# Second cross attention's keys, mask and values: GpSimd's large operations to other engines, and split keys read back in 8 transfers of 56 rows

## Chip, cores and metric

The kernel runs on the 8 cores of one Trainium2 chip, with no traffic between cores: each batch element is computed by four cores, which repeat the shared part of the work and each finish 32 of the 128 output columns. The metric is the device time in microseconds (us) of the slowest core. Lower is better. VectorE, ScalarE, GpSimd, TensorE and SyncE stand in the profile as DVE, ACT, POOL, PE and SP.

## What is computed

Six sublayers on a stream `x` of 2 x 128 x 128 with a context of 2 x 2048 x 128, all in float32: a cross attention, a linear attention with decay, a mixture of experts, a second cross attention with 16 heads of 8 columns, a causal self attention, and a soft mixture of experts. The change is in the second cross attention:

```python
q = _split_heads(query @ wq_k + wq_b, H)      # H = 16 heads, dh = 8
k = _split_heads(key_in @ wk_k + wk_b, H)     # key_in = value = the context
v = _split_heads(value @ wv_k + wv_b, H)
logits = jnp.einsum('bhqd,bhkd->bhqk', q, k) / jnp.sqrt(jnp.asarray(dh, q.dtype))
neg = (1.0 - mask.astype(q.dtype)) * -1000000000.0
attn = jax.nn.softmax(logits + neg[:, None, :, :], axis=-1) * group_prob[:, None, :, :]
out = jnp.einsum('bhqk,bhkd->bhqd', attn, v)
```

## The kernel before

Everything of one core stays in SBUF, and the order of work is written out by hand, engine by engine, with semaphores between them. Each engine runs its own list in order, so a wait holds all that stands behind it. All DMA transfers are issued by SP, in one list.

**Keys.** While the first cross attention still runs, TensorE projects the keys of all 2048 context rows into PSUM (`project_keys`, L909 to L911). VectorE adds the bias into `k_full` (`bias_keys`, L597 to L600), ScalarE rounds to bfloat16 (`first_part`, L380 to L382), VectorE subtracts that (`without_first`, L608 to L611), ScalarE rounds the rest (`second_part`, L384 to L386), and GpSimd writes what is left as a third bfloat16 part (`third_part`, L320 to L322), each for two halves of 1024 columns. SP stores the three parts of a half to HBM (`k_dram`, L256 to L260) and, once all six stores have landed, reads them back so that each head's 8 rows lie in the partitions where a matmul contracts over them (L262 to L268).

A score is the sum of six products of a query part and a key part (`PRODUCTS`, L29). Each product takes 8 partitions, so a tile of scores contracts over 48 rows (`ROWS`); the two halves of the context are two tiles, at partitions 0 and 64. The key rows of the products are runs of parts 0 to 2, 0 to 1 and 0 (`KEY_RUNS`), so three transfers of 24, 16 and 8 rows fill a tile. They are issued first for heads 0 to 3 (8 KB a row, semaphore `keys_in0`), then for heads 4 to 15 (24 KB a row, `keys_in1`): 12 transfers, 576 KB being the largest. Behind them on SP stand the weights of the last sublayer: `wu`, `wd`, `bd` and `wg` (L272 to L279), 4.7 MB. After the last scores two transfers of 1 MB each (`in_bgu`, L283) repeat a bias over partitions 0 to 63 and then 64 to 127.

**Scores.** `scores` (L1010 to L1029) waits for `keys_in0` at head 0 and for `keys_in1` at head 4. TensorE's list runs three heads ahead: the scores of head i + 3 stand among the transposes of head i (`transpose_quarter`, L1049) and the products with values (`weigh_values`, L1065).

**Mask and values.** GpSimd turns the integer mask into an added float (L327 to L330), and adds the value bias to `v` in SBUF (L332 to L336) after ScalarE has copied the projected values there (`copy_values`, L388 to L391). TensorE projects the values in four groups (`project_values`, L953 to L960), two ahead of the linear attention and two ahead of the mixture of experts.

**The stream.** Between these the three small sublayers run as chains of short operations. Each begins with a normalisation (`normalise`, L529 to L538), whose inverse root is GpSimd's (`inverse_root`, L300 to L302), so GpSimd's list alternates between small roots and large operations.

Of the kernel before, what the change touches and what calls it, by code (L numbers as in the profile page):

```python
# [28 lines left out]
PRODUCTS = ((0, 0), (0, 1), (0, 2), (1, 0), (1, 1), (2, 0))  # L29
KEY_RUNS = ((0, 3), (3, 2), (5, 1))  # L30
# [56 lines left out]
kp_psum kp_biased kp_first kp_left kp_second k_parts k_saved keys_in0 keys_in1 vp_psum v_copied v_ready  # L87
# [31 lines left out]
def build(nc, a, out, k_dram):  # L119
    with ExitStack() as ctx:  # L120
# [120 lines left out]
        def _(sp):  # L241
# [20 lines left out]
            for n, heads in enumerate((slice(0, FIRST_HEADS), slice(FIRST_HEADS, HEADS))):  # L262
                for tile in range(2):
                    for product, count in KEY_RUNS:
                        row = TILE * tile + DH * product
                        sp.dma_start(keys[row:row + DH * count, heads, :],  # L266
                                     k_dram[tile, 0:count, :, heads].rearrange("p d h t -> (p d) h t"))\
                          .then_inc(s[f"keys_in{n}"], 16)  # L268
# [22 lines left out]
        def _(pool):  # L291
# [28 lines left out]
            def third_part(half):  # L320
                pool.wait_ge(s["kp_second"], half + 1)
                pool.tensor_tensor(part(2, half), k_full[:, half, :], part(1, half), ALU.subtract).then_inc(s["k_parts"], 1)  # L322

            third_part(0)
            inverse_root(1)
            third_part(1)
            inverse_root(2)  # L327
            pool.wait_ge(s["mask1_in"], 16)
            pool.tensor_scalar(mask1[:, :], mask1[:, :].bitcast(I32), -MASKED, MASKED, ALU.mult, ALU.add)\
                .then_inc(s["mask1_ready"], 1)  # L330
            inverse_root(3)
            for half in range(2):  # L332
                pool.wait_ge(s["v_copied"], 2 * half + 2)
                rows = v[:, half * 8:half * 8 + 8, :]
                pool.tensor_tensor(rows, rows, w["wv1_b_rows"].unsqueeze(1).to_broadcast([128, 8, D]), ALU.add)\
                    .then_inc(s["v_ready"], 1)  # L336
# [22 lines left out]
        def _(act):  # L359
# [20 lines left out]
            def first_part(half):  # L380
                act.wait_ge(s["kp_biased"], half + 1)
                act.activation(part(0, half), k_full[:, half, :], ACT.Copy).then_inc(s["kp_first"], 1)  # L382
# [24 lines left out]
            copy_values(1)  # L407
            copy_values(2)
# [107 lines left out]
        def _(dve):  # L516
# [80 lines left out]
            def bias_keys(half):  # L597

                dve.wait_ge(s["kp_psum"], 2 * half + 2)
                dve.tensor_scalar(k_full[:, half, :], wide(half), w["wk1_b"], None, ALU.add).then_inc(s["kp_biased"], 1)  # L600

            bias_keys(0)
# [3 lines left out]
            bias_keys(1)  # L606

            def without_first(half):  # L608

                dve.wait_ge(s["kp_first"], half + 1)  # L610
                dve.tensor_tensor(k_full[:, half, :], k_full[:, half, :], part(0, half), ALU.subtract).then_inc(s["kp_left"], 1)  # L611

            without_first(0)
            without_first(1)
            dve.wait_ge(s["s0_exp"], 4)
            link(dve.tensor_reduce(den0, den0_parts, AX_X, ALU.add))
            step(dve.reciprocal(rinv0, den0))

# [5 lines left out]

            dve.wait_ge(s["o0_psum"], 1)
            dve.tensor_copy(t1[:, :], ps[:, 6, 0:N]).then_inc(s["o0_ready"], 1)

# [244 lines left out]
        def _(pe):  # L872
# [80 lines left out]
            def project_values(q):  # L953

                if q % 2 == 0:
                    pe.wait_ge(s["kp_biased"], q // 2 + 1)
                for n in range(4):
                    t = (4 * q + n) * 128
                    ins = mm(ps[:, q, n * 128:(n + 1) * 128], ctx_t[:, t:t + 128], w["wv1"], start=True, stop=True)
# [52 lines left out]
            def scores(i, half):  # L1012

                if half == 0:
                    if i == 0:
                        pe.wait_ge(s["keys_in0"], 16 * 2 * len(KEY_RUNS))
# [305 lines left out]
```

## Time and profile before

| | us |
|---|---|
| device time, median of 3 runs | 178.96 (178.69 to 178.97) |
| span of the profiled execution, slowest core (core 3) | 176.9 |
| spans of the 8 cores in it | 173.6 to 176.9 |
| PE busy | 151.2 (85%) |
| DVE busy | 120.0 (68%) |
| ACT busy | 88.1 (50%) |
| POOL busy | 61.8 (35%) |

The span runs from the first to the last instruction of core 3. The profile gives no device time of its own execution beside the span; the runs' median is 2.1 us above the span, and that stands for what lies around it. Windows and start times below are us from the span's start, on core 3.

### The profile page before, as it was taken

How to read it: one execution, taken by the hardware profiler on the slowest of the kernel's cores; microseconds unless marked ns; L12 is line 12 of the kernel's file. 1: busy time of each engine (PE TensorE's matmuls, PEld its weight loads, DVE VectorE, ACT ScalarE, POOL GpSimd, SP SyncE). 2: the span in 40 equal slices, each digit the busy share in tenths (PEclk: the TensorE clock that was granted, in tenths of full speed). 3: DMA queues.
4: the chain of work that ended last, by engine and by line, in shares of the span. 5: the costliest groups of instructions: out<-in, count | busy, mean ns of one | idle time of the engine just before them, and what ended most of it. 6: DMA issues, size and time to landing. Idle time of an engine off the chain costs nothing.

```text
span 176.9 us, 3013 instructions; the slowest of 8 cores (173.6 to 176.9 us)
## 1 busy us (share of the span) xinstructions
PE 151.2 (85%) x1142; PEld 105.0 (59%) x1142; DVE 120.0 (68%) x267; ACT 88.1 (50%) x146; POOL 61.8 (35%) x65
## 2 busy tenths in 40 slices
PE   7799893679679994069999999999999986999994
PEld 7653782567567782046566565656667865545564
DVE  1348799486777459008989898998953435698761
ACT  2420991117303677026888888868951210574330
POOL 5200036150463017217667655576667101000000
PEclk9999999579975569557999999999999999699996
DMA  4999997749998989897200000000498000000000
GB/s 66 308 276 372 330 335 224 228 82 150 143 98 113 107 94 118 90 394 317 126 0 4 2 0 4 0 0 6 115 196 167 0 0 4 0 0 0 6 2 4
DMA packets 3823, 19.81 MB, mean 112 GB/s; under 512 B 672, under 2 KB 928, under 8 KB 2848
## 3 DMA queue, kind: packets, MB, share of 16 engines
q1 hardware_dynamic: 3808, 19.61, 49.1%
q8 instruction: 9, 0.15, 0.4%
q14 instruction: 6, 0.05, 0.1%
HBM read 18.02 MB, written 1.59 MB: 111 GB/s over the span
## 4 chain that ended last, share of the span: by engine, by line
PE 53%; DMA 28%; issue 6%; DVE 5%; SPq 4%; POOL 2%; ACT 1%; POOLq 0%; DVEq 0%
DMA keys_space<-k_dram 19%; PE ps L1049 18%; PE ps L1065 10%; DMA early<-in_mask 6%; PE ps L1028 5%; PE ps L1182 4%; SPq L266 3%; DMA k_dram<-saved 2%; PE ps L932 2%; PE ps L1075 2%; PE ps L1164 2%; PE ps L1209 2%; PE ps L1202 2%; PE ps L1191 2%; PE ps L1159 1%
## 5 line engine op out<-in xcount | busy, mean ns | idle before, releaser
L346 POOL TENSOR_TENSOR weighted<-pc,g_t 128x512 f32<-128x512 f32 x31 | 39.6, 1282 | 37.5 <-ACT pc L437 36.8
L1049 PE MATMUL ps<-start,lg 128*128 128x128 f32 x256 | 37.4, 293 | 0.0
L1049 PEld LDWEIGHTS ps<-start,lg 128*128 128x128 f32 x256 | 29.7, 149 | 8.4 <-issue 7.3
L428 ACT ACTIVATE lg<-lg,cols 128x2048 f32<-128x2048 f32 x16 | 32.0, 1998 | 3.5 <-DVE cols L723 3.5
L735 DVE TENSOR_TENSOR weighted<-ps,g_t 128x512 f32<-128x512 f32 x33 | 22.5, 690 | 7.5 <-PE ps L1049 6.3
L437 ACT ACTIVATE pc<-ps 128x512 f32<-128x512 f32 x31 | 18.3, 592 | 17.7 <-PE ps L1049 17.6
L723 DVE CUSTOM_DVE_ANT_1 lg<-ps,mask 128x1024 f32<-128x1024 f32 x16 | 19.5, 1217 | 10.7 <-PE ps L1049 8.1
L723 DVE CUSTOM_DVE_ANT_1 lg<-ps,mask,cols 128x1024 f32<-128x1024 f32 x16 | 20.4, 1276 | 1.6 <-PE ps L1028 1.3
L883 PE MATMUL ps<-ones 128*128 128x128 f32 x120 | 20.5, 331 | 1.0 <-POOL ones L304 1.0
L1028 PE MATMUL ps<-keys_space,queries 48*128 48x512 bf16 x64 | 13.6, 428 | 8.3 <-DMA keys_space<-k_dram 8.3
L883 PEld LDWEIGHTS ps<-ones 128*128 128x128 f32 x120 | 18.8, 240 | 2.3 <-issue 1.4
L1065 PE MATMUL ps<-weighted,v 128*32 128x256 f32 x256 | 19.7, 391 | 0.0
L1028 PEld LDWEIGHTS ps<-keys_space,queries 48*128 48x128 bf16 x64 | 3.0, 94 | 19.5 <-issue 10.2
L302 POOL TENSOR_TENSOR rstd<-ve,minus_half 128x1 f32<-128x1 f32 x6 | 3.3, 544 | 25.8 <-DVE ve L534 25.8
L322 POOL TENSOR_TENSOR saved<-early,saved 128x1024 bf16<-128x1024 f32 x2 | 4.2, 2122 | 17.4 <-ACT saved L386 17.4
L878 PE MATMUL ps<-start,xn 128*128 128x128 f32 x6 | 2.3, 378 | 8.7 <-DVE xn L538 8.7
L1065 PEld LDWEIGHTS ps<-weighted,v 128*32 128x32 f32 x256 | 5.5, 109 | 4.8 <-issue 4.0
L538 DVE TENSOR_SCALAR xn<-x,mv,rstd 128x128 f32<-128x128 f32 x5 | 7.2, 1440 | 1.5 <-POOL rstd L302 1.3
L423 ACT ACTIVATE queries<-ps 128x512 bf16<-128x512 f32 (+2 forms) x5 | 2.6, 510 | 10.5 <-PE ps L1008 10.5
L373 ACT ACTIVATE lg<-lg,cols 128x512 f32<-128x512 f32 x4 | 3.2, 804 | 7.3 <-DVE cols L592 7.3
L878 PEld LDWEIGHTS ps<-start,xn 128*128 128x128 f32 x6 | 0.9, 154 | 9.8 <-DVE xn L538 9.8
L501 ACT ACTIVATE weighted<-ps 128x256 f32<-128x256 f32 x8 | 3.1, 382 | 5.9 <-PE ps L1191 5.9
(230 smaller groups left out, 237.3 us busy)
## 6 DMA issues: line engine op xcount, KB each, us to landing
early<-in_wu SPq DMA_DIRECT2D x1, 2048.0 KB, 38.4
context<-in_wg SPq DMA_DIRECT2D x1, 2048.0 KB, 43.9
keys_space<-in_bgu SPq DMA_DIRECT2D x2, 1024.0 KB, 10.4
k_dram<-saved SPq DMA_DIRECT2D x6, 256.0 KB, 3.9
keys_space<-k_dram SPq DMA_DIRECT2D x2, 576.0 KB
context<-in_ctx_t SPq DMA_DIRECT2D x2, 512.0 KB, 8.0
early<-in_mask SPq DMA_DIRECT2D x2, 512.0 KB, 9.3
context<-in_ctx_r SPq DMA_DIRECT2D x1, 1024.0 KB, 12.6
```

Of the source, the lines that this page charges most:

```text
L266: sp.dma_start(keys[row:row + DH * count, heads, :], k_dram[tile, 0:count, :, heads].rearrange("p d h t -> (p d) h t"))\
L346: pool.tensor_tensor(weights[i // 2 % 2][:, 4 * q:4 * q + 4, i % 2, :], pc[:, n % COPIES, :].rearrange("p (c n) -> p c n", c=4), g_t[:, 4 ...
L428: act.activation(ring[i % 3], ring[i % 3], ACT.Exp, bias=mn[:, 2 * (i % 3) + 1:2 * (i % 3) + 2], scale=-1.0, accum_out=den1[:, i:i + 1]).t ...
L437: act.activation(pc[:, n % COPIES, :], ps[:, QUARTER_BANKS[i][q], :], ACT.Copy).then_inc(s["pt_copied"], 1)
L538: dve.tensor_scalar(xn[:, :], xin, mv[:, 0:1], rstd[:, :], ALU.subtract, ALU.mult).then_inc(s["xn_ready"], 1)
L723: dve.tensor_tensor_reduce(ring[i % 3].rearrange(quarters, r=2, f=2)[:, half], ps[:, 2 * half:2 * half + 2, :], mask1.rearrange(quarters, ...
L735: dve.tensor_tensor(weights[i // 2 % 2][:, 4 * q:4 * q + 4, i % 2, :], ps[:, QUARTER_BANKS[i][q], :].rearrange("p (c n) -> p c n", c=4), g ...
L883: mm(ps[:, bank, 0:128], ones[:, :], ones[:, :], start=True, stop=True)
L1028: ins = mm(ps[:, 2 * half + tile, :], queries[rows, i, :], keys[rows, i, half * 512:(half + 1) * 512], start=True, stop=True)
L1049: ins = tp(ps[:, bank, n * 128:(n + 1) * 128], ring[i % 3][:, c * 128:(c + 1) * 128], ident)
L1065: ins = mm(ps[32 * j:32 * j + 32, VALUE_BANKS[g], 0:256], v[:, c, 32 * (i // 4):32 * (i // 4) + 32], weights[g % 2][:, c, :, :].rearrange( ...
L1182: ins = mm(ps[64 * j:64 * j + 64, bank + p % 2, 0:F1], slots_t[:, 2 * p + j, :], weight[:, 2 * p + j, :], start=True, stop=True)
```

## The change

It does five things. (1) The bias of the keys is no longer added by an operation of its own: ScalarE's first rounding reads PSUM and adds it, and VectorE's subtraction reads PSUM and adds it again. (2) The third key part is VectorE's. (3) The mask is converted by ScalarE, between two copies of values. (4) The value bias is added by TensorE, as a matmul of a row of ones with the bias row ahead of each group of values, and GpSimd's two additions go. (5) A seventh product (key part 1 with query part 2) is added, and the products are ordered so that a tile's key rows are part 2 and then parts 0 and 1 three times over. One transfer of 48 rows reads parts 0 and 1 three times (a source with an outer step of 0 and a count of 3), another of 8 rows reads part 2: 8 transfers in place of 12, 56 rows a tile in place of 48.

```diff
-PRODUCTS = ((0, 0), (0, 1), (0, 2), (1, 0), (1, 1), (2, 0))
-KEY_RUNS = ((0, 3), (3, 2), (5, 1))
+PRODUCTS = ((0, 2), (0, 0), (0, 1), (1, 0), (1, 1), (2, 0), (2, 1))
+KEY_COPIES = 3
...
                 for tile in range(2):
-                    for product, count in KEY_RUNS:
-                        row = TILE * tile + DH * product
-                        sp.dma_start(keys[row:row + DH * count, heads, :],
-                                     k_dram[tile, 0:count, :, heads].rearrange("p d h t -> (p d) h t"))\
-                          .then_inc(s[f"keys_in{n}"], 16)
+                    row = TILE * tile
+                    sp.dma_start(keys[row + DH:row + ROWS, heads, :],
+                                 k_dram[tile, 0:2, :, heads].rearrange("p d h t -> (p d) h t").unsqueeze(0)
+                                 .to_broadcast([KEY_COPIES, 2 * DH, heads.stop - heads.start, HALF]))\
+                      .then_inc(s[f"keys_in{n}"], 16)
+                    sp.dma_start(keys[row:row + DH, heads, :], k_dram[tile, 2, :, heads]).then_inc(s[f"keys_in{n}"], 16)
...
@@ gpsimd
-            third_part(0)
             inverse_root(1)
-            third_part(1)
             inverse_root(2)
-            pool.wait_ge(s["mask1_in"], 16)
-            pool.tensor_scalar(mask1[:, :], mask1[:, :].bitcast(I32), -MASKED, MASKED, ALU.mult, ALU.add)\
-                .then_inc(s["mask1_ready"], 1)
             inverse_root(3)
-            for half in range(2):
-                pool.wait_ge(s["v_copied"], 2 * half + 2)
-                rows = v[:, half * 8:half * 8 + 8, :]
-                pool.tensor_tensor(rows, rows, w["wv1_b_rows"].unsqueeze(1).to_broadcast([128, 8, D]), ALU.add)\
-                    .then_inc(s["v_ready"], 1)
...
@@ scalar
             def first_part(half):
-                act.wait_ge(s["kp_biased"], half + 1)
-                act.activation(part(0, half), k_full[:, half, :], ACT.Copy).then_inc(s["kp_first"], 1)
+                act.wait_ge(s["kp_psum"], 2 * half + 2)
+                act.activation(part(0, half), wide(half), ACT.Identity, bias=w["wk1_b"]).then_inc(s["kp_first"], 1)
...
             copy_values(1)
+            act.wait_ge(s["mask1_in"], 16)
+            act.activation(mask1[:, :], mask1[:, :].bitcast(I32), ACT.Copy, scale=-MASKED, bias=MASKED).then_inc(s["mask1_ready"], 1)
             copy_values(2)
...
@@ vector
+            def without_first(half):
+
+                dve.wait_ge(s["kp_first"], half + 1)
+                dve.scalar_tensor_tensor(out=k_full[:, half, :], in0=wide(half), scalar=w["wk1_b"], in1=part(0, half),
+                                         op0=ALU.add, op1=ALU.subtract).then_inc(s["kp_left"], 1)
+
+            def third_part(half):
+
+                dve.wait_ge(s["kp_second"], half + 1)
+                dve.tensor_tensor(part(2, half), k_full[:, half, :], part(1, half), ALU.subtract).then_inc(s["k_parts"], 1)
...
@@ tensor, project_values
                 if q % 2 == 0:
-                    pe.wait_ge(s["kp_biased"], q // 2 + 1)
+                    pe.wait_ge(s["kp_left"], q // 2 + 1)
+                if q == 0:
+                    pe.wait_ge(s["third_in"], 16)
+                mm(ps[:, q, :], ones[0:1, :], w["wv1_b_rows"][0:1, :].unsqueeze(1).to_broadcast([1, 4, 128]), start=True, stop=False)
                 for n in range(4):
                     t = (4 * q + n) * 128
-                    ins = mm(ps[:, q, n * 128:(n + 1) * 128], ctx_t[:, t:t + 128], w["wv1"], start=True, stop=True)
+                    ins = mm(ps[:, q, n * 128:(n + 1) * 128], ctx_t[:, t:t + 128], w["wv1"], start=False, stop=(n == 3))
...
@@ tensor, scores and weigh_values
-                        pe.wait_ge(s["keys_in0"], 16 * 2 * len(KEY_RUNS))
+                        pe.wait_ge(s["keys_in0"], 16 * 4)
...
-                        pe.wait_ge(s["keys_in1"], 16 * 2 * len(KEY_RUNS))
+                        pe.wait_ge(s["keys_in1"], 16 * 4)
...
-                    pe.wait_ge(s["v_ready"], 2)
+                    pe.wait_ge(s["v_copied"], 4)
```

SP's list at the key transfers, before, from the stores to `k_dram` to the first tile of heads 4 to 15 (a row gives the line, the destination and source, and the shape of the destination: rows x elements of 2 bytes):

```order
L260 DMA k_dram<-saved 16x8x1024 x6
L266 DMA keys_space<-k_dram 24x4096
L266 DMA keys_space<-k_dram 16x4096
L266 DMA keys_space<-k_dram 8x4096
L266 DMA keys_space<-k_dram 24x4096
L266 DMA keys_space<-k_dram 16x4096
L266 DMA keys_space<-k_dram 8x4096
L266 DMA keys_space<-k_dram 24x12288
L266 DMA keys_space<-k_dram 16x12288
L266 DMA keys_space<-k_dram 8x12288
```

The same place now, to the first of the weights behind it:

```order
L260 DMA k_dram<-saved 16x8x1024 x6
L265 DMA keys_space<-k_dram 48x1x4096
L269 DMA keys_space<-k_dram 8x4096
L265 DMA keys_space<-k_dram 48x1x4096
L269 DMA keys_space<-k_dram 8x4096
L265 DMA keys_space<-k_dram 48x1x12288
L269 DMA keys_space<-k_dram 8x12288
L265 DMA keys_space<-k_dram 48x1x12288
L269 DMA keys_space<-k_dram 8x12288
L273 DMA early<-in_wu 128x4096
```

A tile's three transfers became two, and nothing else moved on SP.

VectorE's list from the first cross attention's last scores to its output, before (L600 adds the keys' bias, L605 copies transposed weights, L611 subtracts the first part, L626 copies the attention's output `t1`, L629 begins the sum that becomes `x[1]`, L633):

```order
L600 TENSOR_SCALAR early<-ps,first 128x1024
L605 COPY weighted<-ps 128x512 x2
L600 TENSOR_SCALAR early<-ps,first 128x1024
L611 TENSOR_TENSOR early<-early,saved 128x1024 x2
L616 TENSOR_REDUCE cols<-cols 128x1
L617 RECIPROCAL cols<-cols 128x1
L626 COPY t<-ps 128x128
L629 TENSOR_TENSOR xb<-start,first 128x128
L630 TENSOR_TENSOR xb<-xb,folds 128x128
L633 SCALAR_TENSOR_TENSOR x<-ps,cols,xb 128x128
```

And now (L589 subtracts the first part from PSUM, L595 writes the third part, L614 is the copy of `t1`):

```order
L599 COPY weighted<-ps 128x512 x2
L601 TENSOR_REDUCE cols<-cols 128x1
L602 RECIPROCAL cols<-cols 128x1
L589 SCALAR_TENSOR_TENSOR early<-ps,first,saved 128x1024 x2
L595 TENSOR_TENSOR saved<-early,saved 128x1024
L614 COPY t<-ps 128x128
L595 TENSOR_TENSOR saved<-early,saved 128x1024
L618 TENSOR_TENSOR xb<-start,first 128x128
L619 TENSOR_TENSOR xb<-xb,folds 128x128
L622 SCALAR_TENSOR_TENSOR x<-ps,cols,xb 128x128
```

Four operations over 1024 columns before and four now, but one of the third parts stands ahead of the copy of `t1`, and the other behind it.

## Rows read from the trace of the kernel before

**Rows 1.** The page: share of the chain that ended last, by line

```profile
DMA keys_space<-k_dram 19%; PE ps L1049 18%; PE ps L1065 10%; DMA early<-in_mask 6%; PE ps L1028 5%; PE ps L1182 4%; SPq L266 3%; DMA k_dram<-saved 2%; PE ps L932 2%; PE ps L1075 2%; PE ps L1164 2%; PE ps L1209 2%; PE ps L1202 2%; PE ps L1191 2%; PE ps L1159 1%
```

**Rows 2.** The chain in order of time: start us, us, what

```profile
29.56 2.10 POOL saved L322
...
32.86 4.21 DMA k_dram<-saved
37.09 0.39 SPq L266
...
42.29 34.27 DMA keys_space<-k_dram
76.61 0.61 PE ps L1028
```

**Rows 3.** PE's timeline about head 4: start us, us, operation, idle before it

```profile
76.61 0.61 PE L1028 MATMUL ps<-keys_space,queries 48*128 48x512 bf16 x2 [8.25 <-DMA keys_space<-k_dram]
```

**Rows 4.** The page: DMA packets of the whole span, by size

```profile
DMA packets 3823, 19.81 MB, mean 112 GB/s; under 512 B 672, under 2 KB 928, under 8 KB 2848
```

**Rows 5.** Windows: us, busy by engine, PEclk, DMA share of 16 engines, GB/s

```profile
54.00:66.00 12.00, 12.00 (x80) 9.32 (x78) 6.50 (x10) 7.02 (x10) 1.77 (x2) 0.56 0.92 102
66.00:76.60 10.60, 2.34 (x17) 1.15 (x14) 5.00 (x10) 3.49 (x5) 4.67 (x4) 0.76 0.95 134
76.60:80.00 3.40, 3.39 (x14) 2.19 (x15) 0.74 (x1) 1.45 (x3) 1.03 (x1) 0.50 0.99 417
128.00:132.00 4.00, 4.00 (x43) 2.61 (x44) 2.10 (x4) 2.45 (x5) 2.09 (x3) 1.00 1.01 213
```

**Rows 6.** DMA view of 120 to 140 us: packets; queue: packets, MB, share

```profile
DMA packets 163, 2.14 MB, mean 107 GB/s; under 512 B 32, under 2 KB 32, under 8 KB 32
q1 hardware_dynamic: 160, 2.10, 48.8%
```

**Rows 7.** The page: DMA issues, KB each, us from issue to landing

```profile
start<-in_start SPq DMA_DIRECT2D x1, 128.0 KB, 2.3
```

**Rows 8.** Timeline, all engines, 20 to 50 us: GpSimd's large operations and VectorE beside them

```profile
20.98 1.27 DVE L600 TENSOR_SCALAR early<-ps,first 128x1024 f32<-128x1024 f32 x1
...
22.17 2.43 DVE L611 TENSOR_TENSOR early<-early,saved 128x1024 f32<-128x1024 f32 x2
...
24.02 1.99 ACT L386 ACTIVATE saved<-early 128x1024 bf16<-128x1024 f32 x2
...
25.14 2.13 POOL L322 TENSOR_TENSOR saved<-early,saved 128x1024 bf16<-128x1024 f32 x1 [17.39 <-ACT saved L386]
25.28 2.13 DVE L629 TENSOR_TENSOR xb<-start,first 128x128 f32<-128x128 f32 x1
...
27.45 0.29 DVE L630 TENSOR_TENSOR xb<-xb,folds 128x128 f32<-128x128 f32 x1
...
29.59 2.13 DVE L538 TENSOR_SCALAR xn<-x,mv,rstd 128x128 f32<-128x128 f32 x1
...
36.80 2.02 DVE L538 TENSOR_SCALAR xn<-x,mv,rstd 128x128 f32<-128x128 f32 x1
...
47.03 2.35 DVE L538 TENSOR_SCALAR xn<-x,mv,rstd 128x128 f32<-128x128 f32 x1
```

**Rows 9.** The same timeline: comparable operations, values and the first scores

```profile
6.72 0.33 DVE L538 TENSOR_SCALAR xn<-start,mv,rstd 128x128 f32<-128x128 f32 x1
...
18.87 1.02 PE L911 MATMUL ps<-context,first 128*128 128x512 f32 x2
...
25.97 1.95 PE L959 MATMUL ps<-second,context 128*128 128x128 f32 x16
...
36.77 0.60 ACT L390 ACTIVATE v<-ps 128x512 f32<-128x512 f32 x1 [2.10 <-PE ps L959]
...
54.12 1.04 PE L1028 MATMUL ps<-keys_space,queries 48*128 48x512 bf16 x4
```

**Rows 10.** The page: ScalarE's operation over 2048 columns

```profile
L428 ACT ACTIVATE lg<-lg,cols 128x2048 f32<-128x2048 f32 x16 | 32.0, 1998 | 3.5 <-DVE cols L723 3.5
```

More of the change, by code:

```diff
@@ L86 @@
 mask1_ready s0_psum s0_masked s0_args s0_exp pt0_psum pt0_ready pt0_late o0_psum o0_ready y0_psum
-kp_psum kp_biased kp_first kp_left kp_second k_parts k_saved keys_in0 keys_in1 vp_psum v_copied v_ready
+kp_psum kp_first kp_left kp_second k_parts k_saved keys_in0 keys_in1 vp_psum v_copied
 decay_exp decay_one decay_log rw_psum rw_ready v0_psum v0_ready st_psum sm_ready ro_psum
@@ L318, in _ @@
                         .then_inc(s["spread_ready"], 1)
-            def third_part(half):
-                pool.wait_ge(s["kp_second"], half + 1)
-                pool.tensor_tensor(part(2, half), k_full[:, half, :], part(1, half), ALU.subtract).then_inc(s["k_parts"], 1)
-            third_part(0)
             inverse_root(1)
-            third_part(1)
             inverse_root(2)
-            pool.wait_ge(s["mask1_in"], 16)
-            pool.tensor_scalar(mask1[:, :], mask1[:, :].bitcast(I32), -MASKED, MASKED, ALU.mult, ALU.add)\
-                .then_inc(s["mask1_ready"], 1)
             inverse_root(3)
-            for half in range(2):
-                pool.wait_ge(s["v_copied"], 2 * half + 2)
-                rows = v[:, half * 8:half * 8 + 8, :]
-                pool.tensor_tensor(rows, rows, w["wv1_b_rows"].unsqueeze(1).to_broadcast([128, 8, D]), ALU.add)\
-                    .then_inc(s["v_ready"], 1)
             pool.wait_ge(s["se_var"], 1)
@@ L595, in _ @@
             dve.tensor_scalar(lgam, lgam, -1.0, None, ALU.mult).then_inc(s["decay_one"], 1)
[L597 to L602, printed above, removed]
+            def without_first(half):
[5 more added lines that the diff above has]
+                dve.tensor_tensor(part(2, half), k_full[:, half, :], part(1, half), ALU.subtract).then_inc(s["k_parts"], 1)
             for q in range(2):
@@ L605, in _ @@
                 dve.tensor_copy(p0_t[:, q * 512:(q + 1) * 512], ps[:, P0_BANKS[q], :]).then_inc(s["pt0_ready"], 1)
[L606 to L614, printed above, removed]
             dve.wait_ge(s["s0_exp"], 4)
@@ L617, in _ @@
             step(dve.reciprocal(rinv0, den0))
+            without_first(0)
+            without_first(1)
             def embedding_statistics(*tiles):
@@ L623, in embedding_statistics @@
                     step(dve.bn_stats(se_stats[:, t, :], se[:, t, :]))
+            third_part(0)
             dve.wait_ge(s["o0_psum"], 1)
             dve.tensor_copy(t1[:, :], ps[:, 6, 0:N]).then_inc(s["o0_ready"], 1)
+            third_part(1)
             dve.wait_ge(s["fold_ready"], 3)
```

## The prediction, as it was put on record

> **What bounds the kernel now.** I read the page's chain first, then that chain in order of time, then TensorE's timeline where it stops, then the DMA views. The chain's largest line is no engine's: it is the read-back of the keys, 19% of the span, ahead of each line of TensorE [rows 1]. In order of time it reads: GpSimd's second third part ends at 31.66 us, the last store lands at 37.07, the first key transfer is issued at 37.09, the last lands at 76.56, and TensorE's scores of head 4 start at 76.61 [rows 2]. TensorE had done all it could ahead of them and stood idle for 8.25 us [rows 3]. From there to the end the chain is nearly all TensorE. So one number decides: the time at which `keys_in1` is full. Every us later than 76.6 is a us on the kernel, since nothing in the state of heads 0 to 3 differs when head 4's scores start. Earlier, at most the 8.25 us come back, plus what the queries come earlier.
>
> How fast the keys come back is in the windows. While key rows move, the 16 DMA engines are 92% to 95% busy and deliver 102 to 134 GB/s; as soon as the last key has landed, the weights behind them go at 417 GB/s [rows 5]. So the keys are not limited by bytes, but by which engines carry them and where they write.
>
> Two rows tell more. **Engines per transfer.** Every transfer ends with one packet of under 512 B for each engine that took part: the two 64-row transfers of 120 to 140 us show 32 such packets, 16 each [rows 6]. Over the whole span there are 672 [rows 4]. Of these 128 are the output's rows of 128 B; 544 are left for 37 transfers. 25 of them have 128 or 64 rows (or 16 outer entries, the stores) and make 400. The 12 key transfers share 144: 12 for each 24-row one, 16 for each 16-row one and 8 for each 8-row one is 4 x 36 = 144, exactly. The count of engines is the largest number up to 16 that divides the outermost count. **Rate of an engine.** At 417 GB/s an engine moves 26.1 GB/s. In the two 64-row transfers all 16 work too, yet the window shows 213 GB/s [rows 5], 13.3 GB/s an engine; the queue's 48.8% of 16 engines over 20 us is 156 engine-us for 128 rows of 16 KB, 1.22 us a row, which is the same rate [rows 6]. Writing into 64 partitions halves it: the engines share ways into SBUF in pairs.
>
> **The key transfers after.** The new 48-row transfer has an outermost count of 3 on its source and 48 on its destination. Rows show no transfer with unlike counts on its two sides, so the number of engines is bounded by 16 (if 48 decides) and 3 (if both must be divided, as 3 is the largest number that divides 3 and 48). I take 3: an engine's share must be the same bytes on both sides, and 3 is the only cut of both. The Trainium skill, DMA: Bandwidth & Descriptors, section Why a DMA increments its semaphore by 16 and not by 1, says just this, that both access patterns' slowest dimensions must be divided, and its Rules for kernel authors warn that a leading broadcast of c copies confines a transfer to c engines; the trace's 144 agree with the divisor part.
>
> With 3 engines, each carries one copy: 16 rows of a tile, at partitions 8 to 23, 24 to 39 and 40 to 55. Over two tiles and both groups of heads that is 32 rows of 8 KB and 32 of 24 KB, and the 8-row transfers put one more of each size a tile on eight engines, these three among them: 34 x 32 KB = 1.114 MB on each. The rate is bounded above by 26.1 GB/s, and below by 102 / 16 = 6.4 GB/s, that of engines now in the key transfers; the latter has 16 engines crowd into 48 rows and is far from three. Between them stands 13.3 GB/s. 
>
> - Parts ready. ScalarE's second parts end at 25.0 and 26.0 as now [rows 8]. VectorE, 1.22 us each (L611's two took 2.43), ends the third parts at about 26.3 and 27.9, where GpSimd ended at 27.3 and 31.7 [rows 8]. The four 1024-column operations of VectorE are 2 x 1.27 + 2 x 1.22 us before and after.
> - Stores. SP issues six, some 0.6 us each, from 26.3; the last by about 30.1. With the 4.2 us from issue to landing [rows 2] the keys can be issued at **34.3**, 2.8 us earlier than now.
> - Keys. 34.3 + 2.0 (issue to landing of a small transfer, 2.3 less its bytes [rows 7]) + 1.114 MB / 13.3 GB/s = 83.8 gives **120.1 us**. Heads 0 to 3 (34 rows of 8 KB) land at 57.2; scores start at 54.1 now [rows 9].
> - Head 4 starts 43.5 us later, so the span is 176.9 + 43.5 = 220.4. With the 2.1 us around it: **222.5 us** against the runs' 178.96. What is behind the keys on those three engines (the last sublayer's weights, about 11 us at 26.1 GB/s) lands at 131, far ahead of use.
>
> **The other parts, all hidden behind that.** GpSimd's large operations hold up VectorE: L629 took 2.13 us beside one, where its twin L630 took 0.29; L538 took 2.13, 2.02 and 2.35 beside them and 0.33 alone [rows 8, 9]. Without them these four give back 7.3 us on the way to the queries. Against it: the copy of `t1` waits behind a third part (+1.2), the next one stands before `x[1]` (+1.2), and four bias matmuls over 512 columns at 1.0 us each [rows 9] lengthen TensorE's list (+1.7 to +4). So the queries come 1 to 3 us earlier. The mask costs ScalarE 2.0 us [rows 10] between two copies of values, ahead of the second of which it now idles for 2.1 us [rows 9]. Dropping one wait and holding two PSUM banks until 24.7 costs nothing, as values are projected from 26.0 [rows 9]. If the keys were early, this cover would be gone, and the sum would be 1 to 3 us.
>
> **Rivals.**
> 1. *Three engines, each at full rate* (no sharing): 1.114 MB / 26.1 GB/s = 42.7 us, keys at 79.0, 2.4 us later than now: **181.4 us**. For it: three engines can hardly fill SBUF's ways. Against: the 64-row rows show pairs at half rate. Chance 0.20.
> 2. *The other side: all 16 engines carry the 48 rows.* Then engines 0 to 7 have 3 + 1 rows a tile, as now 2 + 1 + 1, and the same 39.5 us from issue to landing end at 73.8: 2.8 us earlier, **176.2 us**. It decides as soon as `keys_in1` is full before 76.6. Its bounds: seven sixths of the bytes at the present rate (46.1 us) end at 80.4, 182.7 us; rows spread well and at full rate bring back the 8.25 us and the 1 to 3 of the queries, 168 us. That the transfer ignores the repeated dimension is what this needs. Chance 0.20, of it 0.14 faster.
> 3. Something between, as two engines that drift apart and share less (some 190 to 210 us): 0.05.
>
> **Numbers.** The forecast has 0.55. Its own range is 214 to 231 (14 to 12.1 GB/s, start 1 us off). The whole range has to take in rival 1 and half of rival 2, since the forecast alone leaves out too much: 177 to 230 leaves out the lower part of rival 2 (0.12) and the forecast's upper end. A change of 0.2% (0.36 us) is about what can be told here. Faster: 0.15, from rival 2. Same: 0.02. Slower: 0.83.
>
> **What the profile after would show.** Right: the packets under 512 B fall from 672 to 572 (3 for each 48-row transfer and 8 for each 8-row one, 44 in place of 144); DMA near 30 to 50 GB/s once the weights on the other engines are through; the chain with some 85 us of key read-back; scores of head 0 at 57, head 4 at 120; L538 near 0.35 us each. Rival 1 shows the same 572 and head 4 at 79. Wrong altogether: 624 such packets (16 engines for each 48-row transfer), or head 4 before 76.6.

## The result, and the profile after

The changed kernel takes 220.85 us (219.5 to 222.94, 4 runs) against 178.93 us (178.69 to 178.97) of the kernel before on the same chip: 1.234 times as long, 95% interval 1.2267 to 1.2412. Here and below the ratios are taken from fast runs alone, while the medians and ranges in us take in the runs in which some cores were granted a lower clock. The profiled execution's slowest core is core 3 again, span 219.6 us. Windows and start times are from that span's start.

The page, DMA packets by size and the chain by line (as [rows 4] and [rows 1]):

```profile
DMA packets 3755, 20.33 MB, mean 93 GB/s; under 512 B 572, under 2 KB 828, under 8 KB 2748
...
PE ps L1041 16%; DMA keys_space<-k_dram 13%; PE ps L1057 8%; PE ps L1020 5%; DMA early<-in_mask 5%; PE ps L1174 3%; DMA k_dram<-saved 2%; PE ps L872 2%; ACT lg L360 2%; SPq L260 1%; PE ps L1067 1%; PE ps L1000 1%; PE ps L1183 1%; PE ps L1194 1%
```

The chain in order of time, about the keys (as [rows 2]):

```profile
29.66 5.16 DMA k_dram<-saved
...
37.02 28.83 DMA keys_space<-k_dram
65.90 1.04 PE ps L1020 x4
...
79.70 41.26 another core or an unknown queue
```

TensorE's timeline, scores of head 0 and head 4 (as [rows 3]), and SP's first key transfer:

```profile
34.83 0.85 SPq L265 DMA_DIRECT2D keys_space<-k_dram  x1
...
65.90 1.04 PE L1020 MATMUL ps<-keys_space,queries 56*128 56x512 bf16 x4 [5.93 <-DMA keys_space<-k_dram]
...
121.01 0.60 PE L1020 MATMUL ps<-keys_space,queries 56*128 56x512 bf16 x2 [41.31 <-DMA keys_space<-k_dram]
```

The chain names a releaser for only the first of the two waits. The second, 41.26 us, stands there as "another core or an unknown queue"; the timeline says what it is, as TensorE's idle time of 41.31 us ahead of head 4 ended with `keys_space<-k_dram`. Read together, the two give 13% + 18.8% of the chain to the read-back. The packets under 512 B are 572, as three engines for each 48-row transfer make it.

Windows (as [rows 5]):

```profile
27.00:34.00 7.00, 7.00 (x19) 3.80 (x18) 2.93 (x11) 0.87 (x2) 0.56 (x1) 0.53 0.89 264
34.00:45.00 11.00, 10.25 (x29) 6.10 (x28) 2.70 (x11) 3.16 (x4) 0.55 (x1) 0.50 0.59 84
45.00:50.00 5.00, 4.62 (x15) 3.18 (x15) 2.21 (x11) 2.23 (x5) 0.00 (x0) 0.50 0.96 147
50.00:58.00 8.00, 6.96 (x52) 6.34 (x51) 3.72 (x15) 2.27 (x4) 0.55 (x1) 0.92 0.93 185
58.00:66.00 8.00, 2.00 (x23) 1.54 (x23) 2.19 (x17) 0.77 (x2) 1.65 (x1) 0.72 1.07 227
66.00:80.00 14.00, 13.45 (x92) 9.81 (x90) 9.01 (x15) 8.04 (x11) 2.84 (x3) 0.67 0.31 77
80.00:121.00 41.00, 0.00 (x0) 0.00 (x0) 2.65 (x5) 1.87 (x3) 2.18 (x2) 0.53 0.16 49
```

Three things are to be seen. From 80 to 121 us, 16% of 16 engines, that is two to three, move 49 GB/s, and TensorE does nothing. From 45 to 66 the keys and the weights behind them go at 147 to 227 GB/s together, at a DMA share of 0.93 to 1.07; the weights alone went at 417 once the keys had landed before [rows 5]. And TensorE is full from 27 to 45, at a granted clock of 0.50 to 0.53, the lower of its two levels (1.2 GHz). The last shows in the stream ahead of the queries:

```profile
24.96 1.23 DVE L595 TENSOR_TENSOR saved<-early,saved 128x1024 bf16<-128x1024 f32 x1 [0.44 <-ACT saved L373]
26.30 1.22 DVE L595 TENSOR_TENSOR saved<-early,saved 128x1024 bf16<-128x1024 f32 x1
...
29.91 0.35 DVE L527 TENSOR_SCALAR xn<-x,mv,rstd 128x128 f32<-128x128 f32 x1
...
30.77 2.07 PE L948 MATMUL ps<-third,ones 1*128 1x512 f32 x2
...
39.62 0.35 DVE L527 TENSOR_SCALAR xn<-x,mv,rstd 128x128 f32<-128x128 f32 x1
...
56.01 0.35 DVE L527 TENSOR_SCALAR xn<-x,mv,rstd 128x128 f32<-128x128 f32 x1
```

The normalisations (L527, L538 before) take 0.35 us each instead of 2.02 to 2.35 [rows 8], but the last of them ends at 56.36, where it ended at 49.38: 7 us later. Each bias matmul (L948) takes 2.07 us for its two passes at the lower clock; a 512-column product took 1.02 at the higher one [rows 9].

### The profile page after: what moved, and what is told of

The parts are those of the page before. It is cut to its first block, busy times and chain, and to the rows that moved or that the text cites. A ratio compares the mean times of both kernels' runs of the same rounds, so it can differ in the third digit from the quotient of the medians.

```text
span 219.6 us, 3022 instructions; the slowest of 8 cores (211.4 to 219.6 us)
## 1 busy us (share of the span) xinstructions
PE 160.6 (73%) x1150; PEld 107.9 (49%) x1150; DVE 112.3 (51%) x267; ACT 89.9 (41%) x147; POOL 51.2 (23%) x60
## 2 busy tenths in 40 slices
DMA packets 3755, 20.33 MB, mean 93 GB/s; under 512 B 572, under 2 KB 828, under 8 KB 2748
## 4 chain that ended last, share of the span: by engine, by line
PE 45%; DMA 20%; another core or an unknown queue 19%; issue 4%; DVE 3%; ACT 3%; SPq 3%; POOLq 0%; POOL 0%; DVEq 0%
PE ps L1041 16%; DMA keys_space<-k_dram 13%; PE ps L1057 8%; PE ps L1020 5%; DMA early<-in_mask 5%; PE ps L1174 3%; DMA k_dram<-saved 2%; PE ps L872 2%; ACT lg L360 2%; SPq L260 1%; PE ps L1067 1%; PE ps L1000 1%; PE ps L1183 1%; PE ps L1194 1%
## 5 line engine op out<-in xcount | busy, mean ns | idle before, releaser
L1020 PE MATMUL ps<-keys_space,queries 56*128 56x512 bf16 x64 | 13.4, 428 | 47.4 <-DMA keys_space<-k_dram 47.2
L1041 PE MATMUL ps<-start,lg 128*128 128x128 f32 x256 | 36.8, 289 | 0.1
L1041 PEld LDWEIGHTS ps<-start,lg 128*128 128x128 f32 x256 | 29.2, 147 | 8.5 <-issue 7.3
L1020 PEld LDWEIGHTS ps<-keys_space,queries 56*128 56x128 bf16 x64 | 3.0, 94 | 58.5 <-DMA keys_space<-k_dram 47.7
L872 PEld LDWEIGHTS ps<-ones 128*128 128x128 f32 x120 | 19.5, 247 | 2.9 <-issue 1.9
L951 PEld LDWEIGHTS ps<-second,context 128*128 128x128 f32 x32 | 7.1, 327 | 5.9 <-issue 5.9
L951 PE MATMUL ps<-second,context 128*128 128x128 f32 x32 | 8.3, 441 | 0.0
L412 ACT ACTIVATE queries<-ps 128x512 bf16<-128x512 f32 (+2 forms) x5 | 2.5, 510 | 13.3 <-PE ps L1000 13.3
L948 PE MATMUL ps<-third,ones 1*128 1x512 f32 x8 | 8.0, 1097 | 0.0
L531 DVE COPY xnt<-ps 128x128 f32<-128x128 f32 x5 | 1.5, 293 | 12.0 <-PE ps L867 12.0
L895 PE MATMUL ps<-context,t 128*128 128x512 f32 x8 | 5.7, 874 | 0.0
```

The lines of the kernel that those rows point to most:

```text
L872: mm(ps[:, bank, 0:128], ones[:, :], ones[:, :], start=True, stop=True)
L948: mm(ps[:, q, :], ones[0:1, :], w["wv1_b_rows"][0:1, :].unsqueeze(1).to_broadcast([1, 4, 128]), start=True, stop=False)
L1020: ins = mm(ps[:, 2 * half + tile, :], queries[rows, i, :], keys[rows, i, half * 512:(half + 1) * 512], start=True, stop=True)
L1041: ins = tp(ps[:, bank, n * 128:(n + 1) * 128], ring[i % 3][:, c * 128:(c + 1) * 128], ident)
```

## Experiments

Each kernel computes the whole result (those with seven products the seventh too), and each ratio is to the kernel before, timed beside it on the same chip. The groups of runs below are from four chips. Starts are those of the profiled execution's slowest core unless said otherwise.

### Which half of the change costs the time

The transfers and the seventh product put alone into the kernel before; and the moved operations alone, with the six products and twelve transfers of before.

```diff
 a1_transfers_alone, against before
+ PRODUCTS, KEY_COPIES and the key transfers of the change (part 5), nothing else
 b1_engines_alone, against the changed kernel
- PRODUCTS, KEY_COPIES and the key transfers of the change
+ PRODUCTS, KEY_RUNS and the key transfers of before
```

> The kernel before with the seventh product and the 8 transfers alone; GpSimd keeps its large operations. Theory (three engines carry each 48-row transfer, two of them sharing a way into SBUF, and all else is hidden behind it): the packets under 512 B are 572, the keys of heads 4 to 15 are issued at 37.1 instead of 34.8 us and land 2 us later than in the changed kernel, near 123 us, so the device time is 221 to 226 us. Rival (part of the loss comes from the operations that moved between engines): below 217 us.

> The changed kernel with the six products and 12 transfers of the kernel before: the moved operations alone. Theory: packets under 512 B are 672 again, the keys are issued 2 to 3 us earlier than before and head 4 starts at 74 to 75 us, while head 0 starts near 60 us, later than the 54.1 us of before, because TensorE's projection of the values ran at the 1.2 GHz clock; head 4 is wanted about 14 us after head 0, so both meet at 74 us: 176 to 178 us. Rival (the later queries are not hidden, they decide): 180 us or more. Rival (GpSimd's relief pays in full): 172 us or less.

Transfers alone: 221.9 us (218.85 to 227.48), ratio 1.2359 (1.2243 to 1.2476), 572 packets under 512 B. Moved operations alone: 175.76 us (175.16 to 176.3), 0.2 us under the range expected, ratio 0.9872 (0.982 to 0.9924), 672 packets. On its slowest core, core 4, the keys are issued at 36.25, and TensorE's timeline shows the scores of head 0 and head 4:

```profile
54.11 0.60 PE L1019 MATMUL ps<-keys_space,queries 48*128 48x512 bf16 x4
...
74.69 0.61 PE L1019 MATMUL ps<-keys_space,queries 48*128 48x512 bf16 x2 [10.15 <-DMA keys_space<-k_dram]
```

The transfers cost all of it: their ratio alone, 1.2359, is that of the whole change, 1.234, within the intervals. The moved operations are worth 1.3% (0.8% to 1.8%) where the keys come as before, and nothing that shows in the changed kernel.

### Rows and bytes, or the cut over engines

The same 48 rows from the same source, as three transfers of 16 rows:

```diff
-                    sp.dma_start(keys[row + DH:row + ROWS, heads, :], ...to_broadcast([KEY_COPIES, ...]))
+                    for copy in range(KEY_COPIES):
+                        base = row + DH + 2 * DH * copy
+                        sp.dma_start(keys[base:base + 2 * DH, heads, :],
+                                     k_dram[tile, 0:2, :, heads].rearrange("p d h t -> (p d) h t"))
```

> The changed kernel with each 48-row transfer cut into three of 16 rows, the same rows and bytes, 16 transfers in all. Theory: each runs on 16 engines (packets under 512 B: 12 x 16 + 4 x 8 = 224 for the keys, 752 in all); engines 0 to 7 carry four rows a tile as in the kernel before, so the keys land at 74 to 80 us and the device time is 177 to 183 us. Rival (the bytes of the seventh product or the number of SBUF rows decide, not the cut over engines): over 200 us.

176.83 us (175.37 to 180.18), ratio 0.9902 (0.9859 to 0.9945). The page's DMA packets:

```profile
DMA packets 3935, 20.33 MB, mean 117 GB/s; under 512 B 752, under 2 KB 1008, under 8 KB 2928
```

TensorE's timeline at head 4:

```profile
74.67 0.61 PE L1021 MATMUL ps<-keys_space,queries 56*128 56x512 bf16 x2 [10.65 <-DMA keys_space<-k_dram]
```

Bytes (20.33 MB) and key rows are those of the changed kernel; the four 48-row transfers have become twelve of 16 engines: 752 = 572 - 4 x 3 + 12 x 16. Head 4 starts 46 us earlier. The seventh product costs nothing that shows: 0.9902 here against 0.9872 with six products, intervals that overlap. This settles the cause: the same rows and bytes cost nothing when 16 engines carry them, and the transfer with the leading repeat is carried by three.

### What those engines share, and with whom

Two runs ask for the rate of the three engines. In one, copies one and two go in a 32-row transfer (source repeated twice, so two engines) and the third by itself in 16 rows. In the other, the changed kernel issues the last sublayer's weights only after the keys have landed (SP waits on `keys_in1` ahead of L273).

```diff
 d1_two_copies
+                    rows = k_dram[tile, 0:2, :, heads].rearrange("p d h t -> (p d) h t")
+                    sp.dma_start(keys[row + DH:row + 5 * DH, heads, :], rows.unsqueeze(0).to_broadcast([2, ...]))
+                    sp.dma_start(keys[row + 5 * DH:row + ROWS, heads, :], rows)
 g1_weights_later
+            sp.wait_ge(s["keys_in1"], 16 * 4)
...
             sp.dma_start(wu, a["wu"]).then_inc(s["wu_in"], 16)
```

> The changed kernel with two copies in a transfer of 32 rows (source repeated twice) and the third copy in a transfer of 16 rows. Theory: 2 engines carry each 32-row transfer (packets under 512 B for the keys: 4 x (2 + 16 + 8) = 104, 632 in all), their blocks at partitions 8 to 23 and 24 to 39 share no way into SBUF, so each goes at its full 26 GB/s: 36 rows of 32 KB, 1.18 MB, in 45 us, head 4 at 82 us (85 with the weights beside), 183 to 188 us, though fewer engines carry more bytes each. Rival (an engine in a repeated transfer moves 13 GB/s in itself, whatever partitions it writes): 1.18 MB in 88 us, head 4 at 125 us, 225 us or more.

> The changed kernel, with the last sublayer's weights issued only when the keys of heads 4 to 15 have landed. In the changed kernel the keys of heads 0 to 3 landed at 65.9 us where the prediction had 57.2, and those of heads 4 to 15 took 55 us where it had 63. Theory (the weights on the other 13 engines write the same ways into SBUF and slow the first keys by 8 to 9 us; the two sharing engines take 1.82 us a row of 24 KB while they share and less while they do not): the first keys land near 57 us, the rest 50 to 55 us later, head 4 starts at 107 to 112 us, 207 to 213 us in all. Rival (the weights cost the keys nothing): 219 to 222 us as before the edit.

The 32-row version took 210.08 us (208.68 to 210.53), ratio 1.1809 (1.1739 to 1.1879), with the 632 packets expected, but both forecasts of the time missed. Later weights took 210.65 us (210.07 to 211.49), ratio 1.1798 (1.1734 to 1.1862), as expected. Its timeline on core 4, first key transfer and head 4:

```profile
35.09 0.85 SPq L265 DMA_DIRECT2D keys_space<-k_dram  x1
...
107.57 0.61 PE L1021 MATMUL ps<-keys_space,queries 56*128 56x512 bf16 x2 [37.02 <-DMA keys_space<-k_dram]
```

Its windows on core 4:

```profile
58.00:66.00 8.00, 7.65 (x87) 5.97 (x86) 7.37 (x25) 4.47 (x8) 1.65 (x1) 1.00 0.20 60
66.00:80.00 14.00, 3.96 (x30) 2.47 (x28) 6.34 (x11) 6.08 (x8) 5.01 (x4) 0.73 0.20 60
...
82.00:84.00 2.00, 0.00 (x0) 0.00 (x0) 0.00 (x0) 0.00 (x0) 0.00 (x0) 0.50 0.18 61
84.00:86.00 2.00, 0.00 (x0) 0.00 (x0) 0.00 (x0) 0.00 (x0) 0.00 (x0) 0.50 0.12 25
...
90.00:100.00 10.00, 0.00 (x0) 0.00 (x0) 0.00 (x0) 0.00 (x0) 0.00 (x0) 0.50 0.12 34
100.00:107.00 7.00, 0.00 (x0) 0.00 (x0) 0.00 (x0) 0.00 (x0) 0.00 (x0) 0.50 0.10 28
```

Three engines at work (0.20 of 16) move 60 GB/s, the two left at the end (0.12 and 0.10) 28 to 34. The step from 61 to 25 GB/s at 84 us is where the middle engine has done: its 1.114 MB from 37.1 to 84 are some 24 GB/s, an estimate, not far below the 26.1 of an engine at 417 GB/s. That leaves some 36 of the 60 for the other two, so the pair has 28 to 36 GB/s between them all the way. Over the whole: 1.114 MB from 37.1 (issue and 2.0) to 107.5 is 15.8 GB/s. With the weights beside them the same bytes took until 121.0 on core 3. By core, head 4 starts at 105.9 to 109.7 here and at 111.8 to 121.0 in the changed kernel: the weights' rows cost the keys 7 us in the middle and 11 on the slowest core. Head 0 starts at 55.5 to 61.5 here, and at 63.5 to 66.0 there. In the changed kernel's core 3 the rate stays at 56 to 61 GB/s until 105 us. Its middle engine has some 11 us of weights behind its keys, which would make 95 with the 84 of here; by this estimate, across two cores, it was held up by the weights too, by some 10 us.

The two edits together, then the same with SP waiting for the keys of heads 0 to 3 before it issues those of heads 4 to 15:

```diff
 d2_two_copies_later: d1_two_copies and
+            sp.wait_ge(s["keys_in1"], 16 * 6)
...
             sp.dma_start(wu, a["wu"]).then_inc(s["wu_in"], 16)
 d3_groups_apart: d2_two_copies_later and
+                if n == 1:
+                    sp.wait_ge(s["keys_in0"], 16 * 6)
```

> The kernel with two copies in a transfer of 32 rows and one in a transfer of 16, with the weights issued only after all keys. With them beside, head 4 started at 107 us where 82 to 85 was expected. Theory (blocks at 8 to 23 and 24 to 39 share no way into SBUF; all the excess came from the weights): 36 rows of 32 KB at 26 GB/s an engine, head 0's keys at 48, head 4 at 82 us, 183 to 186 us. Rival (two engines reading the same source rows slow each other): head 4 stays above 95 us, 197 us or more.

> The kernel of 197.92 us (copies one and two in a transfer of 32 rows, weights behind the keys), and SP issues the transfers of heads 4 to 15 only when those of heads 0 to 3 have landed. The two engines of the 32-row transfers then carry 36 rows of 8 KB by themselves, and 36 of 24 KB beside the other engines' rows. Theory: what is slower than a full-rate engine (58 GB/s for two, row 0.28 us for 8 KB, 0.85 us for 24 KB) comes from the rows of 24 KB that all 16 engines write at the same time into the same partitions. Apart, the first group lands some 12 us after its issue, at 49 to 51, no wait at head 0; the second group then takes 33 to 37 us and head 4 starts at 84 to 89 (96.36 now): 186 to 191 us. Rival: the rows are slow by their own (the same source read twice, or 8 KB rows into these partitions); then the first group lands at 60 again, and head 4 starts at 100 or later: 201 us or more.

The two edits together: 197.92 us (197.13 to 199.0), ratio 1.1081 (1.1003 to 1.1159), where the theory had 183 to 186; the time is that of the rival, two engines that slow each other by reading the same rows. With the groups apart: 198.62 us (197.96 to 199.26), ratio 1.1194 (1.1093 to 1.1295). SP's timeline of the latter on core 4, the first transfer of either group:

```profile
36.66 0.74 SPq L268 DMA_DIRECT2D keys_space<-k_dram  x1
...
51.83 0.61 SPq L268 DMA_DIRECT2D keys_space<-k_dram  x1
```

And its windows there:

```profile
36.00:45.00 9.00, 8.25 (x24) 5.12 (x23) 2.70 (x11) 3.16 (x4) 0.55 (x1) 0.50 0.23 68
45.00:50.00 5.00, 4.62 (x14) 2.81 (x13) 0.89 (x5) 0.01 (x1) 0.00 (x0) 0.50 0.13 52
50.00:55.00 5.00, 5.00 (x26) 4.25 (x24) 2.05 (x10) 2.67 (x6) 0.00 (x0) 0.63 0.50 88
55.00:60.00 5.00, 3.96 (x31) 3.44 (x30) 2.65 (x11) 1.83 (x3) 0.55 (x1) 1.00 0.86 103
60.00:65.00 5.00, 4.93 (x68) 3.79 (x66) 4.59 (x20) 1.85 (x4) 1.65 (x1) 1.00 0.49 67
...
85.00:97.00 12.00, 0.00 (x0) 0.00 (x0) 0.00 (x0) 0.00 (x0) 0.00 (x0) 0.50 0.13 51
```

Alone (0.13, two engines) the two move 51 to 52 GB/s, 26 each, full rate, though both read the same rows: repeated source rows are not slow, and engines whose blocks are 16 partitions apart do not share. The rival falls, here and for the run before. The first group lands 15.2 us after its issue, near the 13.3 of two engines at full rate (36 rows of 8 KB, 0.295 MB at 26.1 GB/s, and 2.0). The second, issued from 51.83, ends at 98.28 (head 4 on this core), 46.5 us instead of 35.9. My forecast of 84 to 89 for head 4 missed. An account that fits is that holding the groups apart only moves the crowd: the second group has 16-row transfers of its own, and from 50 to 60 half to 0.86 of the 16 engines are busy for 88 to 103 GB/s together, about what four of them carry elsewhere. The rate of the kernel before, 102 to 134 GB/s at 92% to 95% busy [rows 5], looks alike. The Trainium skill, SBUF — State Buffer, Door 1: The DMA port swizzle, puts four neighbouring partitions, with the four 32 further on, behind one port; 16 neighbouring rows then reach four ports, an estimated 108 GB/s by its figure of 27. The windows of 88 to 103 lie just under that, though the two engines' rows are in them too. That the two engines' lost 10 us is this crowding is argued from the windows; no run took the 16-row transfers away and left the rest.

### What the moved operations are worth, and TensorE's clock

To see them, the keys have to be early. Storing all six products' rows to HBM (twelve stores) makes the read-back one transfer of 48 different rows a tile and group: four transfers, each on 16 engines.

```diff
 f1_stored_copies, against before
-                for p in range(PARTS):
-                    sp.dma_start(k_dram[half, p].rearrange("d h t -> h d t"), k_parts[:, p, at])
+                for row, (_, p) in enumerate(PRODUCTS):
+                    sp.dma_start(k_dram[half, row].rearrange("d h t -> h d t"), k_parts[:, p, at])
...
+                    sp.dma_start(keys[row:row + ROWS, heads, :], k_dram[tile, :, :, heads].rearrange("p d h t -> (p d) h t"))
 h1_stored_engines: the same in b1_engines_alone
```

> The kernel before with the rows of all six products stored to HBM (12 stores of 256 KB instead of 6) and read back in one transfer of 48 rows a tile (4 transfers, source and destination both with 48 rows). Theory (what the keys cost is how many ways into SBUF a transfer uses at a time): each runs on 16 engines, three neighbouring rows each, so that all eight ways of a tile's half are used; packets under 512 B 12 x 16 + 4 x 16 for keys and stores, in all 19 x 16 + 12 x 16 ... = 688; stores land 3 to 5 us later, keys of heads 4 to 15 by 62 to 66 us, no wait at head 4: 169 to 172 us. Rival (the read of HBM is the limit): the keys still take 39 us from issue, later than now: 180 us or more.

> The same six stored products on top of the moved operations (changed kernel with its transfers undone). Theory: keys of heads 4 to 15 by 60 to 64 us, no wait at head 4, head 0 at 54 to 60 us decides: 166 to 172 us, faster than both kernels. Rival (the queries come later with the bias matmuls, now uncovered): not faster than the kernel before with stored copies.

Without the moved operations 172.68 us (172.41 to 175.12), ratio 0.9664 (0.9631 to 0.9697), 0.7 us above the range expected, with the 688 packets of 16 engines each and no wait for keys at head 4 on any core; with them 173.18 us (172.3 to 174.28), ratio 0.9682 (0.9632 to 0.9731). The second forecast missed and its rival held: uncovered, the moved operations gain nothing. Head 0 starts at 53.2 to 56.8 by core without, at 52.3 to 60.1 with them. Core 3 with them, granted clock in the third column from the end:

```profile
27.00:40.00 13.00, 12.25 (x34) 7.30 (x34) 5.58 (x22) 3.44 (x5) 1.10 (x2) 0.54 1.01 273
40.00:52.00 12.00, 11.62 (x40) 8.45 (x40) 2.95 (x14) 3.24 (x6) 0.00 (x0) 0.50 0.92 155
```

Core 3 without them:

```profile
27.00:40.00 13.00, 7.55 (x35) 6.29 (x34) 9.06 (x23) 1.92 (x4) 5.24 (x5) 0.74 0.94 236
40.00:52.00 12.00, 9.07 (x66) 7.43 (x65) 8.53 (x27) 4.51 (x8) 5.15 (x3) 1.00 0.96 171
```

By core, with them, head 0 follows the clock: 0.85 and 0.87 on core 0 go with 52.32, 0.53 and 0.51 on core 2 with 60.12. Two runs ask whether the bias matmuls do it: value bias back on GpSimd and no such matmuls; or as many matmuls of as many columns, with all 128 rows.

```diff
 h2_stored_values_on_gpsimd: h1_stored_engines, GpSimd's two additions to v back, and
-                mm(ps[:, q, :], ones[0:1, :], w["wv1_b_rows"][0:1, :].unsqueeze(1).to_broadcast([1, 4, 128]), ...)
 h3_bias_with_full_rows: h1_stored_engines and
-                mm(ps[:, q, :], ones[0:1, :], w["wv1_b_rows"][0:1, :].unsqueeze(1).to_broadcast([1, 4, 128]), ...)
+                mm(ps[:, q, :], ident, w["wv1_b_rows"].unsqueeze(1).to_broadcast([128, 4, 128]), ...)
```

> The kernel with all six products stored and the moved operations (173.18 us), with one of them moved back: the bias of the values is added by GpSimd again (two operations of some 2.3 us), and TensorE no longer has the four matmuls with one row of ones ahead of the value products. Theory: those matmuls go with the lower clock granted to TensorE from 27 to 52 us (0.53 to 0.87 by core), which brings the queries, and with them head 0, late. Then the clock there is 0.75 or more on most cores, head 0 begins at 52 to 56 us on every core, and the whole takes 168 to 171 us. Rival: the clock falls by other causes, or the two operations of GpSimd hold VectorE's copies up as long as before; then it stays at 172.5 to 174 us.

> The kernel of 173.18 us again, but the four matmuls that bring the bias of the values in multiply the 128 x 128 identity with 128 rows of the bias instead of one row of ones with one row of it: as many instructions and columns, all 128 rows at work. Theory A: that one row alone is at work is what goes with the lower clock; then the clock in 27 to 52 us is 0.75 or more on most cores, head 0 begins at 53 to 56 us, and the whole takes 169 to 171.5 us. Theory B: the rows make no difference; then clock, head 0 (52 to 60 us by core) and time (172 to 174 us) are those of the kernel of 173.18 us.

On GpSimd: 167.98 us (167.39 to 168.86), ratio 0.9413 (0.9373 to 0.9454), as its theory had it, with a clock of 0.87 to 1.00 from 27 to 40 us by core. Full rows: 168.09 us (167.41 to 169.37), ratio 0.9433 (0.9392 to 0.9473); theory A, and 1 us beyond it. Windows of the latter on core 3:

```profile
27.00:40.00 13.00, 11.73 (x69) 8.67 (x70) 8.29 (x33) 5.51 (x8) 1.10 (x2) 1.00 1.02 272
40.00:52.00 12.00, 11.01 (x112) 8.92 (x112) 8.73 (x36) 4.89 (x12) 2.20 (x2) 1.00 0.88 158
```

TensorE's timeline there, scores of head 0:

```profile
48.73 0.60 PE L1017 MATMUL ps<-keys_space,queries 48*128 48x512 bf16 x4
```

The kernel with full rows and the one of 173.18 us differ in one operand pair. On every core the clock from 27 to 40 us is 1.00 instead of 0.53 to 0.85, and head 0 starts at 47.8 to 49.0 instead of 52.3 to 60.1. The rows multiplied, not the count of matmuls, go with the clock, and that was worth 5 us of the whole (4.4 by the ratios, as the two ran on different chips). One row does not always go with the low clock, though: with the moved operations alone, in the first experiment, it was 0.51 to 0.98 from 27 to 40 us by core. Both versions beat both kernels of this study. At head 4 the full rows still wait 4.5 to 6.5 us for keys and the version with GpSimd up to 4.0, now behind the twelve stores, whose issue alone holds SP for 9 to 10 us.

The last run puts the full rows into the changed kernel itself:

```diff
 i1_changed_with_full_rows, against the changed kernel
-                mm(ps[:, q, :], ones[0:1, :], w["wv1_b_rows"][0:1, :].unsqueeze(1).to_broadcast([1, 4, 128]), ...)
+                mm(ps[:, q, :], ident, w["wv1_b_rows"].unsqueeze(1).to_broadcast([128, 4, 128]), ...)
```

> The changed kernel itself, with the four matmuls of the value bias over the 128 rows of the identity in place of one row of ones. Theory: the clock granted to TensorE in 27 to 52 us is 0.9 or more on every core (0.52 to 0.72 in the changed kernel), the queries are ready some 5 us earlier (L527 of the last normalisation before them near 50 in place of 56.0), and nothing of it reaches the end, since the keys of heads 0 to 3 land at 64 to 66 and head 4 starts at 120 to 122 as now: 219 to 222 us. Rival: the lower clock, or the later stream, is part of why the change costs time; then head 4 starts earlier and the time is under 218 us.

220.31 us (218.55 to 220.72), ratio 1.2388 (1.2245 to 1.2531), as the theory had it, where the rival wanted less than 218. The clock from 27 to 40 us is 1.00 on every core, where it was 0.52 to 0.72 in the changed kernel. Windows of core 3:

```profile
27.00:40.00 13.00, 11.87 (x73) 8.79 (x71) 7.77 (x33) 6.33 (x11) 1.10 (x2) 1.00 0.64 183
40.00:52.00 12.00, 6.98 (x57) 5.61 (x55) 5.84 (x31) 2.98 (x6) 2.20 (x2) 0.96 0.90 139
```

And the timeline of core 3, the last normalisation ahead of the queries and the scores of head 0:

```profile
44.02 0.35 DVE L527 TENSOR_SCALAR xn<-x,mv,rstd 128x128 f32<-128x128 f32 x1
...
66.04 1.03 PE L1020 MATMUL ps<-keys_space,queries 56*128 56x512 bf16 x4 [18.07 <-DMA keys_space<-k_dram]
```

The last normalisation ahead of the queries ends at 44.37 instead of 56.36, twice the gain expected, and all 12 us of it go into the wait at head 0: 18.07 us where the changed kernel had 5.93. This shows that the lower clock delayed the stream, and that the keys hid the delay.

## Why the prediction held, and where it did not

- **Three engines: right.** 572 packets, and the run with three 16-row transfers shows that this cut, and not the bytes or the product, is the price.
- **Parts, stores, issue: right.** Third parts end at 26.19 and 27.52 (forecast 26.3 and 27.9), keys are issued at 34.83 (34.3).
- **Two of the three share: right as a mechanism, but the keys' term is mis-sized.** The forecast took 13.3 GB/s, of a row with all 16 engines at work; with no weights beside them the pair has 15.8 each, so the keys take 70.5 us and not 83.8.
- **Nothing else slows them: wrong.** The sum gave the other traffic no price. The weights behind the keys cost 7 to 11 us, and head 0 came at 65.90 instead of 57.2; with the weights later it came at 55.5 to 61.5. What I wrote of the weights was only that they would land in time; that they would take from the keys was not asked.
- **The time itself is in part luck.** On core 3 the two errors, -13.3 us for the rate and +13.7 for the traffic (84.2 from 36.8 to 121.0 in the changed kernel, less the 70.5 of core 4 with the weights later; core 3 took 70.2 there), cancel almost exactly, so head 4 at 121.01 against 120.1 looks better than its working was. They do so on the slowest core alone: from issue to head 4 the eight cores took 75.9 to 86.2 us, the middle 79.6, against 85.8 in the forecast and 70.9 to 73.7 with the weights later. The DMA rate shows the same: 49 GB/s was at the top of the 30 to 50 forecast. The chain has 70.1 us of waiting for keys (28.83 and 41.26), not 85, as the late head 0 split it in two. And the lower end of the forecast's own range, 214, does not follow from its terms: 14 GB/s and a start 1 us earlier give 217.
- **The queries come 1 to 3 us earlier: wrong.** They came about 7 us later on core 3. The bias matmuls were priced at 1.0 us each, at the higher clock, took 2.07 at the lower one, and the rest of TensorE's work beside them slowed as well; nothing was asked about the clock itself. With full rows the stream is 5.0 us earlier than before (44.37 against 49.38). That agrees with the part about GpSimd in the way of VectorE, but does not measure it alone, as the clock differs too: on core 3 it was 0.74 from 27 to 40 us before and 1.00 with full rows. As forecast, all this was hidden behind the keys; what I gave for the uncovered case (1 to 3 us) held for neither version: nothing gained with one row, some 4.5 us with full rows (172.68 to 168.09).
- **Rival 1** (each engine at full rate) comes near for the middle engine alone, some 24 GB/s with the weights later. **Rival 2** needed 16 engines; the three-transfer version comes close to what it would have given, 176.83 us against its 176.2. **Rival 3**, 190 to 210 us, is not what was measured; but the pair did share less than forecast, 15.8 GB/s each and not 13.3, and no run asks whether that is its drifting apart.

## What to carry to other kernels

A DMA whose source begins with a repeat of c is carried by c engines here: count the small end packets of each transfer before believing a number of transfers, and split such a transfer or store the copies. When a stretch is limited by a few engines, price the traffic issued behind it as well, not only whether that traffic is in time. An operation folded into TensorE as a one-row matmul is not free because its columns are few: look at the granted clock of that stretch, and try the same matmul over all rows.

## What the runs showed of the hardware that was not expected

- Matmuls of one row over 512 columns, among the projections of the values: a granted clock of 0.53 to 0.85 from 27 to 40 us by core with the copies stored, 0.51 to 0.98 in the kernel with the moved operations alone. The same matmuls with 128 rows: 1.00 on all eight cores, and 5.1 us of the whole.
- While three engines' keys were under way, keys and weights together went at 147 to 227 GB/s, at a DMA share of 0.93 to 1.07, against 417 for the weights alone, and the keys were slowed. Which of the two waits for which, and why so few rows have so large an effect, stays open.
- Two engines into blocks of 16 partitions that lie 16 apart delivered 51 to 52 GB/s, two into blocks 32 apart about 30. With 16-row transfers on all engines beside the two, the core's whole traffic was 88 to 103.
